# Row sums of the attention kept on chip, and the second layer's gate moved into the projection's block

### What does this kernel compute?

```python
q, k = rope(q), rope(k)                                    # b h q d
probs = softmax(q @ k.T / sqrt(8) + causal_mask)
L = eye(s) - tril(probs, -1)
A = solve_triangular(L, diagonal(probs)[..., None] * v, lower=True)
s = A.transpose(0, 2, 1, 3).reshape(b, s, 128) @ Wd.T + bd

logits = xt @ w_g                                          # the gate
top_v, top_i = top_k(logits, 2)
probs = softmax(logits where chosen, else -inf)
# each of the 8 experts takes its first cap = 1280 pairs (token, choice)
g = combine(probs, c_proj[e] @ gelu(c_fc[e] @ xt[chosen]))
```

### What was edited?

1. **Row sums on chip.** The 32 stores and 128 reloads of the sums go, with `sum_dram` and `Rb`. `RT` is now one buffer for all 32 combinations of (batch, head group). `solve_block` takes Z and the sums from it for each sub-block with a 32x32-block transpose on VectorE (`add_before`), followed by a reciprocal of that sub-block's Z, the scaling of the probabilities, and `add_term`, which multiplies the sums and adds them to A on VectorE. GpSimd's addition goes.
2. **The first sub-block's transposes** of the exponentials (2 x 16) move from the start of `solve_block` to the end of `attend`, behind the last sums and ahead of the maxima's transposes.
3. **The gate of the second layer** is no block of its own any more: `route` hands its four engines' pieces to `project_qkv`, which runs them ahead of batch 5 (`ROUTE_AT`), on VectorE behind `lowest(4)`. GpSimd does its part of the gate first, waits for the slots, and then sends; `SENDS` is 40. The gate's matmuls use PSUM banks 5 and 6.
4. **Padding rows and weights.** The padding's memset goes to GpSimd's piece ahead of the first layer, its 8 stores to SyncE's piece of `linear_attention`, ahead of the blank rows of the second layer; the projection's weights are loaded beside the second `normalise`.

```diff
-SENDS = 36
+SENDS = 40
+ROUTE_AT = 5
...
 def project_qkv(...):
...
         def _(pool):
-            nc.gpsimd.memset(pad[:, :], 1.0).then_inc(ones_set, 1)
+            route_pool(pool)
             send(pool)
...
         def _(sp):
-            sp.wait_ge(ones_set, 1)
-            for b in range(B):
-                sp.dma_start(k_stack[b, :, ROWS:].rearrange("h r s t -> r h (s t)"),
-                             pad[:, :].rearrange("p (a q) -> p a q", a=1).broadcast_to([PAD, 2, NSLOT * L])).then_inc(pad_out, 16)
             for n in range(B // 2):
...
         def _(act):
             act.wait_ge(w_in, 64)
             for b in range(B):
+                if b == ROUTE_AT:
+                    route_act(act)
...
             for b in range(B):
+                if b == ROUTE_AT:
+                    lowest(b - 1)
+                    route_dve(dve)
                 rotate(b, 0)
                 rotate(b, 1)
-                if b:
+                if b and b != ROUTE_AT:
                     lowest(b - 1)
...
 def attend(...):
...
-                if now and b >= 2:
-                    store_sums(b - 2)
-                if now and b >= 3:
-                    regroup(b - 3)
...
-                store_sums(B - 2)
-                regroup(B - 3)
-                store_sums(B - 1)
-                regroup(B - 2)
-                regroup(B - 1)
-                sp.wait_ge(sum_in, 16 * 4 * B)
                 sp.wait_ge(v_in, 16 * 4 * B)
...
                 sums(B - 1, LT - 1)
+                for g in range(SUB // TURN):
+                    turn_probs(nc, Ed, ident, bank[g], g)
...
-                    if b >= 2:
-                        dve.wait_ge(sum_out[b % 2], 16 * (b // 2))
-                    nc.vector.tensor_copy(RT[:, b % 2, :, :].rearrange("p u q -> p (u q)"),
+                    nc.vector.tensor_copy(RT[:, LT * b:LT * (b + 1), :].rearrange("p u q -> p (u q)"),
                                           bank[6][:, :]).then_inc(sum_read, 1)
...
+def turn_probs(nc, Ed, ident, out, g):
+    ks = slice(g * TURN // SUB * SUB, (g * TURN // SUB + 1) * SUB)
+    for i in range(TURN):
+        last = nc.tensor.transpose(out[:, i * SUB:(i + 1) * SUB], Ed[ks, :, g * TURN + i], ident[ks, ks])
+    return last
...
 def solve_block(...):
...
-            turn_probs(0)
             for c in range(NSUB):
                 if c + 1 < NSUB:
-                    turn_probs(c + 1)
+                    turn_next(c + 1)
...
-            pool.wait_ge(rb_done, 1)
             for c in range(NSUB):
...
                 nc.gpsimd.memset(diag, 1.0).then_inc(own_done, 1)
-                pool.wait_ge(own_done, 3 * c + 2)
-                nc.gpsimd.tensor_tensor(A[:, :, ts], A[:, :, ts], Rb[:, 0:HD, c * SUB:(c + 1) * SUB], ALU.add).then_inc(own_done, 1)
...
+            def add_term(c, sums):
...
+                base(nc.vector.tensor_tensor(term[:, :, :], sums[:, :, 0:HD],
+                                             rZ[:, qs].rearrange("p (q a) -> p q a", a=1).broadcast_to([P, SUB, HD]), ALU.mult))
+                dve.wait_ge(own_done, 2 * c + 1)
+                base(nc.vector.tensor_tensor(A[:, :, ts], A[:, :, ts], term[:, :, :].rearrange("p q d -> p d q"), ALU.add))
+
+            def add_before(c):
+                qs = slice(c * SUB, (c + 1) * SUB)
+                base(nc.vector.transpose(before[:, :, :], RT[:, :, qs].rearrange("p t q -> p q t")))
+                base(nc.vector.reciprocal(rZ[:, qs], before[:, :, HD]))
+                for g in range(per_sub * c, per_sub * (c + 1)):
...
+                add_term(c, before)
...
             for c in range(NSUB):
+                add_before(c)
                 if c:
-                    scale_probs(c)
                     add_later(c)
```

More of the change, by code:

```diff
@@ L371, in _, with route @@
             link(nc.vector.reciprocal(rstd[:, :], rstd[:, :]))
-def route(nc, name, capacity, rows, slot, wt, eid, const, bank, loads=None):
+def route(nc, name, capacity, rows, slot, wt, eid, const, bank, rank_banks, project=None):
     with ExitStack() as ctx:
@@ L422, in _, with route_dve @@
                 ts = slice(h * NT // 2, (h + 1) * NT // 2)
[L423 to L426 removed]
+                nc.scalar.copy(rows[1][:, ts, 0:D], rows[0][:, ts, 0:D]).then_inc(rows_copied, 1)
+        def route_dve(dve):
             link = Chain(dve, dve_done)
@@ L1231, in turn_probs @@
                         pe.wait_ge(probs_in, g - 1)
-                    for i in range(TURN):
-                        last = nc.tensor.transpose(bank[g % 2][:, i * SUB:(i + 1) * SUB], Ed[ks, :, g * TURN + i], ident[ks, ks])
-                    last.then_inc(probs_turned, 1)
+                    turn_probs(nc, Ed, ident, bank[g % 2], g).then_inc(probs_turned, 1)
             def turn_rows(c):
```

159 lines of the change are left out of this document (72 added, 87 removed).

### Where does the old version spend its time?

How to read it: one execution, slowest core, us unless ns; L and a number is a source line. 1 busy time by engine, 2 the same in 40 slices (tenths; PEclk the granted TensorE clock), 3 DMA queues, 4 the chain that set the end, 5 groups by cost and what they waited for, 6 DMA issues and landing times. The chain is left out here.

```text
span 1440.6 us, 29654 instructions
## 1 busy us (share of the span) xinstructions
PE 972.7 (68%) x10741; PEld 760.5 (53%) x10762; DVE 866.7 (60%) x3503; ACT 466.9 (32%) x1066; POOL 344.1 (24%) x406
## 2 busy tenths in 40 slices
PE   5476699942473138677759777759967759967651
PEld 5265599942331025466636466536656647756541
DVE  5566362218786146666868766868857760056766
ACT  2233344425232003221135421135522218922124
POOL 0277255530074360022110022200002220012220
PEclk9798799985597588868779968779967869968776
DMA  9491699825088746511036420045521006521026
GB/s 218 93 249 51 174 252 239 232 73 141 24 129 262 212 123 165 133 35 28 13 96 159 111 64 27 13 111 145 141 61 38 28 23 193 147 72 34 17 70 175
DMA packets 256177, 164.71 MB, mean 114 GB/s; under 512 B 80960, under 2 KB 238912, under 8 KB 255776
## 3 DMA queue, kind: packets, MB, share of 16 engines
q1 hardware_dynamic: 246880, 143.79, 39.2%
q0 software_dynamic: 9152, 19.02, 4.0%
HBM read 99.12 MB, written 63.63 MB: 113 GB/s over the span
## 5 line engine op out<-in xcount | busy, mean ns | idle before, releaser
L1181 DVE TENSOR_REDUCE mx<-banks 128x1 f32<-128x384 f32 (+3 forms) x352 | 202.8, 635 | 70.9 <-PE banks L1113 59.1
L1336 DVE TENSOR_TENSOR prod<-A,Kst_Pn 128x8 f32<-128x8 f32 (+30 forms) x992 | 179.9, 222 | 8.9 <-POOL A L1290 8.5
L1342 DVE TENSOR_REDUCE A<-prod 128x4 f32<-128x8 f32 (+30 forms) x992 | 174.9, 217 | 0.0
L800 POOL DMA_INDIRECT o_dram<-step_o,step_to x80 | 81.1, 1013 | 287.3 <-ACT step_o L789 275.1
L1161 ACT ACTIVATE Eoff_RT_hidden<-banks 128x256 f32<-128x256 f32 (+2 forms) x192 | 114.9, 599 | 100.5 <-PE banks L1098 91.3
L1096 PE MATMUL banks<-Qexp,Kst_Pn 128*128 128x256 bf16 x640 | 114.8, 281 | 45.3 <-DMA Qmax<-q_stack 38.5
L1163 ACT ACTIVATE Ed<-banks 128x256 f32<-128x256 f32 x256 | 97.9, 382 | 123.0 <-PE banks L1098 123.0
L1109 PE MATMUL banks<-masks,identb 128*128 128x128 bf16 (+2 forms) x352 | 88.3, 251 | 65.7 <-DMA Qmax<-q_stack 54.1
L756 PE MATMUL banks<-step_xT,step_w 128*128 128x256 f32 x320 | 106.6, 491 | 22.5 <-issue 21.9
L1285 POOL TENSOR_TENSOR A<-A,Kst_Pn 128x256 f32<-128x256 f32 x16 | 14.1, 881 | 441.8 <-DVE Rb L1321 427.4
L1113 PE MATMUL banks<-Kst_Pn,Qmax 128*128 128x128 bf16 (+3 forms) x491 | 114.1, 302 | 0.0
(11 more groups left out here) (191 smaller groups left out, 1798.2 us busy)
## 6 DMA issues: line engine op xcount, KB each, us to landing
Kst_Pn<-k_stack SPq DMA_DIRECT2D x32, 512.0 KB, 4.4
rows_dram<-blank SPq DMA_DIRECT2D x12, 858.0 KB, 11.6
e_w<-in_L_w1T_dram SPq DMA_DIRECT2D x39, 256.0 KB, 3.1
e_w<-in_L_w2T_dram SPq DMA_DIRECT2D x39, 256.0 KB, 3.6
c_r<-o_dram SPq DMA_DIRECT2D x32, 256.0 KB, 5.1
sum_dram<-Eoff_RT_hidden SPq DMA_DIRECT2D x32, 256.0 KB, 4.0
Qmax<-q_stack SPq DMA_DIRECT2D x64, 96.0 KB
Qexp<-q_stack SPq DMA_DIRECT2D x64, 96.0 KB
```

Source lines behind the costliest of these rows:

```text
L800: self.nc.gpsimd.indirect_dma_start(self.o_dram, bass.IndirectOffsetOnAxis(self.to[n][:, j:j + 1], 0), self.o[n][:, j, :], None).then_inc( ...
L1181: nc.vector.tensor_reduce(out, logits, AX_X, ALU.max, negate=True).then_inc(max_done, 1)
L1336: nc.vector.tensor_tensor(prod[:, ds, 0:r + 1], A[:, ds, k0:k0 + r + 1], Pn[:, c * SUB + r:c * SUB + r + 1, 0:r + 1].broadcast_to([P, HD / ...
L1342: nc.vector.tensor_reduce(A[:, ds, k0 + r], prod[:, ds, 0:r + 1], AX_X, ALU.add).then_inc(row_done, 1)
```

### How fast was the old version?

| | |
|---|---|
| time, median of 3 runs | 1444.02 us (1443.77 to 1447.59) |
| the profiled execution, and its span | 1442.47 us, 1440.6 us |
| mean granted TensorE clock | 0.807 |
| VectorE busy | 866.7 us (60%) |
| TensorE busy, its weight loads | 972.7 us (68%), 760.5 us |
| ScalarE busy, GpSimd busy | 466.9 us (32%), 344.1 us (24%) |

### What was predicted before the run?

No engine bounds the whole span; stages wait at their seams. Gains of 10.5 + 7.2 + 4.3 + 8.0 + 1.4 = 31.4 us take 1442.47 to 1411.1, plus 1.55 for the median: 1412.6 (own range 1405 to 1420, wider 1400 to 1427).

### What happened to the run time?

Faster: a run takes 1.3% less time than it did.

The changed kernel takes 1426.14 us (median of 6 runs, 1419.44 to 1428.67) against 1443.89 for the kernel before (6 runs, 1442.19 to 1447.59): a ratio of 0.9867, 95% interval 0.9841 to 0.9893. Its profiled execution took 1419.44, the shortest of the six, and has a span of 1417.6 us and a mean granted clock of 0.819. So the spans differ by 23.0 us and the medians by 17.8; the prediction had 31.4 for both.

The account below looks back on a forecast made before the run.

Parts of the forecast that it names:

- rival 2: TensorE at 1.2 GHz at the ends of attend and in solve, sends dear: 12.5 us less gain, 1425; 15%.
- The end of attend: Sums on chip gain 10.5 us in attend 0, 7.2 in attends 1 and 2, 4.3 in attend 3.
- The row sums' traffic: In attend 0, all 3.3 us of load waits go, counted as 3.6; A's loads can start some 4.6 earlier.
- Start of solve: TensorE's 32 remaining transposes end at +6.9 instead of +8.93: 2.0 us for each of four solves, 8.0.
- Sub-blocks 1 to 3: In each solve, VectorE's added operations, 5.1 us, hide under 5.4 of cover: 0 lost, 4 at most.
- The 0.4 for GpSimd and VectorE shutting each other out: GpSimd's multiply of A beside VectorE's new multiply adds an estimated 0.4 us to the chain: 1 less gain.
- The projection: Second layer's projection ends 3.7 us later; 5.1 back in the stage behind it, net gain 1.4.
- The medians: The median of the runs lies 1.55 us above the profiled execution: 1411.1 becomes 1412.6.
- Rival 1: TensorE's clock stays at 2.4 GHz across the seam from attend to solve: 1394 us; 13%.
- Rival 4: The new transpose in solve, reading SBUF at step 128, is slow: 5.0 us decides, 1459 at 6; 4%.
- Rival 5: A's loads also hold the end of attend 1 to 3, 11.5 us stay: 1424 us; 3%.
- Rival 3: Sends are free in the projection: 5 us more gain, 1407.5 us; 10%.

Follow-up runs that it names:

- sends32: The changed kernel with SENDS = 32, 8 sends less: 1434.37 us, ratio 0.9937 to the kernel before.

### Why was the prediction right, and where its sum was not?

The direction, the mechanism (the seams of attend and solve get shorter by the row sums, the projection trades with the stage behind it) and the range (1400 to 1427) held. 1426.1 lies at the range's edge, 13.5 above the forecast, and beside rival 2 (1425). Two terms of the sum were mis-sized.

- **The end of attend** is the larger of them. "At 2.4 GHz, I take half of that, 2.25 in all" is the step that failed: 4.84, the full price, and the maxima wait for it. It is in all four ends: 3 x 2.6 = 7.8 of the 8.4 us that attend 1 to 3 lack; and attend 0, for which the prediction had A's loads late, ends 2.9 us later than with the maxima ahead. The row argued with (8.93/64 at 1.2 GHz) was right; what was not asked was whether such a small transpose scales with the clock at all. Rival 2 came near to the price (2.2 more at each end), for another reason, a clock already down.
- **The row sums' traffic** did go as said: attend 0's waits for loads on the way fell from 3.3 to 0.8 (14.4 in 2 waits, 13.6 the opening one), A's loads start 4.4 us earlier behind the stage's opening.
- **Start of solve** is the other one. "At +2.4, and end at +6.9 instead of +8.93, 2.0 for each" had both parts wrong: TensorE's 32 transposes start at +3.1, because the scaling stands behind a transpose of 1.90 instead of 1.25, and take 4.85 instead of 4.5, so the expert tiles start 1.0 us earlier than before and not 2.0. That VectorE's rows start 5.6 us behind the opening instead of 5.0 costs nothing beside that, as argued. At the same clock the first sub-block gains just this 1.0, near to the prediction's 0.9 for that case. The four solves gave 10.0 in one profile and 8.0 in the other (8.0 predicted), but only 5.9 on average of six, and the luck with the clock hid the mis-sized term. The prediction let the clock rise 2 us sooner or at the old distance; it moves by 6 from one execution to the next.
- **Sub-blocks 1 to 3**: 3 us lost over the solves instead of 0, by the transpose's 1.95 for 1.25. Of the prediction's own signs of being wrong this one came: VectorE idles 1.2/12 = 0.1 us ahead of the later sums, under its 0.2. The 0.4 for GpSimd and VectorE shutting each other out showed as 0.12: GpSimd's multiply takes 1.06 at a solve's opening, against 0.94.
- **The projection** came out right, 3.7 (118.8 against 115.1) as forecast, by two errors that cancel, which is luck. The data was through earlier: from the first of the stacks behind the gate to its end it took 48.9 us with 31 more sends, against 42.4, which makes 0.21 us for each, not 0.27, 2 us less (`sends32` has 3.1 us for 8 sends, 0.39 each, so what one costs stays open). And it was not data that set the end: GpSimd's closing, 5.4 us instead of an opening's 0.9, took 2 us more. Attend(-1) gave 5.4 back (5.1 predicted).
- **The medians.** The changed kernel's two profiled executions were the shortest of their six each, 4.6 and 6.7 us under the medians. Each had one late clock in four; with two or three the solves of the same code took 4 to 8 us more, which is as much as that difference. No profile of a typical execution of the changed kernel itself shows it. The prediction added 1.55.
- Rivals 1, 4 and 5 are out: the clock does fall across the seam, the slow read is 1.95 and not 5 us, and A's loads hold no end of attend 1 to 3. Rival 3 is out by its time (1407.5), and the sends are not free; but what it goes by, that GpSimd's own end decides, is what ended the projection, with a closing of 5.4 us where the prediction had an opening's 0.9.

### What carries over to other kernels?

Before work is moved to where the engine is "at full clock", look whether its price follows the clock at all: small transposes here cost the same at both levels, and did not hold the clock up. Put what the next stage waits for ahead of what only this engine needs. And when a piece of serial work is hidden inside a stage, place it by what it holds back (here stores and sends, 15 us) and not by how well it fills the engine that runs it.

### What did the runs show of the hardware?

- A TensorE transpose of 32 by 128 f32 values takes 0.151 us in a row of 32, at 2.4 as at 1.2 GHz (4.84 and 4.85 for the row), and the clock fell from 2.4 to 1.2 GHz while only such transposes ran (attend 0 of the changed kernel, 598.33 to 603.1).
- The same program gets its clock back 12 or 18 us behind the same opening in different executions. Read off stretches of 0.5 us in the 56 solves of the 14 profiles, it is 11.5 to 14.5 us or 17 to 19.5, and nothing between. What decides it was not found.
- A VectorE 32x32 transpose of 1024 elements for each partition: 1.25 us from PSUM at a step of 32 elements; from SBUF 1.89 to 2.00 at a step of 128, 1.90 to 2.11 at a step of 32.
- A block that ends with GpSimd's row sends closes 4.3 to 6.0 us behind the end of the last one's issue (5.4 to 6.0 in the projection with 40 sends, 4.3 to 4.9 in attend(-1)); one that ends with SyncE's data 2.2 to 2.8 us behind the end of the data.
- A GpSimd copy of 2 values per partition took 0.64 to 0.75 us in all 16 places of the changed kernel where it started beside VectorE's addition with both inputs in SBUF, and ended with it, and 0.19 to 0.40 in the other 24:

```profile
611.59 0.68 DVE L1289 TENSOR_TENSOR A<-A,later_term 128x256 f32<-128x256 f32 x1 [0.92 <-POOL A L1270]
```

```profile
611.61 0.73 POOL L800 COPY step_to<-step_xt 128x2 uint32<-128x2 uint32 x1
```

  The Trainium skill ("SBUF — State Buffer", Who interferes with whom) has that as an exclusive lock for a whole instruction. The trace agrees.
